# Second cross attention of a perceiver block, worked per head with keys on partitions and merged with its query stage

## What was changed

- The first stage projects the keys of layer 0 alone; layer 1's centring of key weights moves to the cell stage.
- The causal stage takes on the 16 extra keys of layer 1 (their projection, norm and layout).
- The experts' loop gets, per turn, one tile of 128 layer-1 keys: a plain float32 product of 512 columns over two chunks of the contraction and a one-row product that adds the bias, and a copy out. Expert weights have four slots instead of six, three filled ahead instead of four, and the loads of layer 1 join the queue of this stage.
- `query1_block`, the second `attend_block` and the first part of `linear_block` become one stage. Keys lie on partitions, 128 to a tile; normed keys are turned; scores are plain float32 products of a tile with a block-diagonal layout of 4 heads by 64 queries; one maximum per query and head is taken over the tiles, turned, spread and subtracted; exponentials are weighed with the values per head on 32-column tiles of PE. POOL scales the keys and adds up the exponentials.
- Two weights of the linear stage (`l1a_wq`, `l1a_wo`) are loaded in that stage and no longer before it.

```diff
 IC, IR = 4, I // 4
-SLOTS, EARLY = 6, 4
...
                 for t in range(KT):
                     pe.wait_ge(ctx_split, t // 2 + 1)
-                    for g in list(range(NG)) + [NG]:
+                    for g in range(NG):
                         if t == 0:
-
-                            if g < NG:
-                                pe.wait_ge(odd_split if g % 2 else even_split, g // 2 + 1)
-                            else:
-                                pe.wait_ge(w1_split, 1)
-                        if g < NG:
-
-                            wait(pe, squared, NG * (t - 1) + g + 1)
-                            out, done = psum[:, g, :], keys_done
-                        else:
-
-                            wait(pe, biased, t - 1)
-                            out, done = psum1[:, t % 2, :], keys1_done
+                            pe.wait_ge(odd_split if g % 2 else even_split, g // 2 + 1)
+                        n = NG * t + g
+                        wait(pe, squared, n - KB + 1)
                         pairs = []
                         for c in range(CC):
                             pairs += split_pairs([x[:, c, t * P:(t + 1) * P] for x in (b["ctxT_hi"], b["ctxT_lo"])],
                                                  [x[:, c, g * 512:(g + 1) * 512] for x in (wh, wl)])
-                        products(pe, out, pairs).then_inc(done, 1)
+                        products(pe, psum[:, n % KB, :], pairs).then_inc(keys_done, 1)
...
+
+                k.arrived(dve, "l1x_wk", "l1x_bk")
+                wk = b["l1x_wk"][:].rearrange("p c (h d) -> p c h d", d=HD1)
+                bk = b["l1x_bk"][:].rearrange("p (h d) -> p h d", d=HD1)
+                mean = b["l1x_wk_mean"]
+                nv.tensor_reduce(mean[:, 0:CC], wk, AX.X, ALU.add)
+                link(dve, nv.tensor_reduce(mean[0:1, CC], bk, AX.X, ALU.add))
+                nv.tensor_scalar(mean[0:1, CC], mean[0:1, CC], 1.0 / HD1, None, ALU.mult)
+                link(dve, nv.tensor_scalar(mean[:, 0:CC], mean[:, 0:CC], 1.0 / HD1, None, ALU.mult))
+                for c in range(CC):
+                    nv.tensor_tensor(wk[:, c], wk[:, c], mean[:, c].unsqueeze(2).to_broadcast([P, H, HD1]), ALU.subtract)
+                nv.tensor_tensor(bk, bk, mean[0:1, CC].unsqueeze(2).to_broadcast([1, H, HD1]), ALU.subtract)
+
...
+                products(pe, ps_r[0:DCA, 2, :], [(b["l1x_ctx_dca"][:, c, :], b["l1x_wdk"][:, c, :]) for c in range(CC)]).then_inc(dca_done, 1)
                 pe.wait_ge(xn_ready, 1)
...
+                k.arrived(dve, "l1x_bk_dca", "l1x_norm_vecs")
+                dve.wait_ge(dca_done, 1)
+                link(dve, nv.tensor_tensor(key[:], ps_r[0:DCA, 2, :], b["l1x_bk_dca"][:], ALU.add))
+                dve.sem_inc(dca_read, 1)
+                centre_heads(k, dve, kh, key_tmp, b["l1x_key_small"], 1e-6)
+                scale_heads(k, dve, kh, b["l1x_key_small"])
+                link(dve, nv.tensor_tensor(kh, kh, kd_w, ALU.mult))
+                nv.tensor_tensor(kh, kh, kd_b, ALU.add).then_inc(dca_ready, 1)
+
                 for n, (first, last) in enumerate(parts):
...
 
                 part(2)
-                part(3)
+                k.load(sp, "ctxT1", k.dram["ctxT"])
+                for e in range(EARLY, SLOTS):
+                    load_expert(k, sp, e)
                 for e in range(SLOTS, E):
-                    part(e - 2)
-
+
+                    part(e - 1)
                     sp.wait_ge(down_done, e - SLOTS + 1)
                     load_expert(k, sp, e)
-                for i in range(E - 2, PARTS):
-                    part(i)
-                for name in ("l1x_ctx_dca", "l1x_vecs", "l1x_norm_vecs", "l1x_wdk", "l1x_wq"):
+                part(E - 1)
+                for name in ("l1x_ctx_rep", "l1x_wdv", "l1x_wv", "l1x_own", "l1x_v_biases", "l1x_wq", "l1x_bq"):
                     k.load(sp, name)
 
...
+                def keys(t):
+                    if t == 0:
+                        k.arrived(pe, "ctxT1")
+                        pe.wait_ge(route_shifted, 1)
+                    wait(pe, keys_stored, t)
+                    products(pe, ps_l[:], [(b["ctxT1"][:, c, t * P:(t + 1) * P], b["l1x_wk"][:, c, :]) for c in range(CC)]
+                             + [(b["ones"][0:1, :].to_broadcast([1, P]), b["l1x_bk"][:])]).then_inc(keys_done, 1)
 
...
 
             @block.vector
...
...
+                    pool.wait_ge(rk_ready, 1)
+                    view = keys[:, t:t + 2, :].rearrange("p t (h d) -> p (t h) d", d=HD1)
+                    ng.tensor_tensor(view, view, rk[:, 0, t:t + 2, :].rearrange("p t h -> p (t h)").unsqueeze(2).to_broadcast([P, 2 * H, HD1]),
+                                     ALU.mult).then_inc(normed, 1)
...
+                def value_rows(t):
+                    wait(pe, v_stored, t - 1)
+                    products(pe, ps[:, t % 2, :], [(b["ctxT1"][:, c, cut(t)], b["l1x_wv"][:, c, :]) for c in range(CC)]).then_inc(v_done, 1)
...
+                        wait(pe, copied, i - 1)
+                    else:
+                        wait(pe, copied, n - 1 if i < 2 else KT + i - 3)
+                    for c in range(2):
+                        last = pe.matmul(slot(half, i)[:, c * 256:(c + 1) * 256], keyT[:, 2 * half + c, cut(t)],
+                                         rows[:, 2 * half + c].rearrange("p j n -> p (j n)"), start=True, stop=True)
+                    last.then_inc(scores_done, 1)
+
...
+                def weigh(half, i):
+                    t = order[i]
+                    pe.wait_ge(exp_done, half * KT + i + 1)
+                    for c in range(2):
+                        for j in range(4):
+                            h = 8 * half + 4 * c + j
+                            last = pe.matmul(out_banks[half][HD1 * j:HD1 * (j + 1), c, 0:T], values[:, t, h * HD1:(h + 1) * HD1],
+                                             in_heads(z[:, half, t, :])[:, c, j], start=(i == 0), stop=(i == KT - 1), tile_position=(0, HD1 * j))
+                    if i == KT - 1:
+                        last.then_inc(values_done, 1)
...
+                k.arrived(pe, "l1x_ctx_rep", "l1x_wdv", "l1x_wv")
+                products(pe, ps_dca, [(b["l1x_ctx_rep"][:, c].rearrange("p h n -> p (h n)"), b["l1x_wdv"][:, c, :]) for c in range(CC)]).then_inc(dv_done, 1)
+                value_rows(0)
+                value_rows(1)
...
+                for t in range(3, KT):
+                    value_rows(t)
...
+                turn_keys(1)
...
+                pe.wait_ge(rows_ready, 1)
+                for i in range(KT):
+                    scores(0, i)
+                    if i + 2 < KT:
+                        turn_keys(i + 2)
...
+                for i in range(KT):
+                    scores(1, i)
+                    if i == 1:
+                        turn_max(0)
...
+                weigh(0, 0)
+                turn_max(1)
+                for i in range(1, KT):
+                    weigh(0, i)
+                for i in range(last_early):
+                    weigh(1, i)
+                add_up(0)
+                for i in range(last_early, KT):
+                    weigh(1, i)
+                add_up(1)
...
+                activation(squares[:, quads[0], :], keys[:, quads[0], :], ACT.Square).then_inc(squared, 1)
+                store_values(0)
+                activation(squares[:, quads[1], :], keys[:, quads[1], :], ACT.Square).then_inc(squared, 1)
...
+                store_keys(0)
+                store_keys(1)
+                for i in range(KT):
+                    copy_scores(0, i)
+                    if i + 2 < KT:
+                        store_keys(i + 2)
...
+                for i in range(KT):
+                    copy_scores(1, i)
...
+                for half in range(2):
+                    for i in range(KT):
+                        act.wait_ge(lowered, half * KT + i + 1)
+                        activation(z[:, half, order[i], :], z[:, half, order[i], :], ACT.Exp, scale=HD1 ** -0.5).then_inc(exp_done, 1)
...
+                    if order[i] == 0:
+                        link(dve, nv.memset(z[0:DCA, half, 0, :], LOWEST))
+                    nv.tensor_tensor(zmax[:, half, :], z[:, half, order[i], :], before, ALU.max).then_inc(maxed, 1)
...
+                def lower(half, i):
+                    if i == 0:
+                        dve.wait_ge(spread, half + 1)
+                    nv.tensor_tensor(z[:, half, order[i], :], z[:, half, order[i], :], ps_max[half], ALU.subtract).then_inc(lowered, 1)
...
+                for n, quad in enumerate(quads):
+                    dve.wait_ge(squared, n + 1)
+                    link(dve, nv.tensor_reduce(ss[:, quad, :], squares[:, quad, :].rearrange("p t (h d) -> p t h d", d=HD1), AX.X, ALU.add))
+                link(dve, nv.tensor_scalar(ss[:], ss[:], 1.0 / HD1, 1e-6, ALU.mult, ALU.add))
+                rsqrt(k, dve, rk[:, 0], ss[:], rk[:, 1])
+                dve.sem_inc(rk_ready, 1)
...
```

(108 more changed lines are left out.)

461 lines of the change are left out of this document (201 added, 260 removed).

## The computation

```python
# x (64, 512) per core; y = context (1024, 256); H = 16 heads, HD = 32, DCA = 16, SCALE = HD ** -0.5
k_dca, v_dca = split(y[-16:] @ Wkv_dca + bkv_dca); k_dca = _ln(k_dca, kn_dca_w, kn_dca_b)   # per head
q = _ln((x @ Wq + bq).reshape(b, s1, H, HD), qn_w, qn_b)
kv = concatenate([y_main @ Wk + bk, y_main @ Wv + bv], axis=-1).reshape(b, s2, H, 2 * HD)   # y_main: 1008 rows
k = _ln(kv[..., :HD], kn_w, kn_b); v = kv[..., HD:]
ctx = _attn(q, k, v) + _attn(q, k_dca, v_dca)          # softmax(q k^T * SCALE) v, per head
x = x + ctx @ Wo + bo
# layer 0 uses the same context: k = rmsnorm(y @ Wk0) with H = 16 heads of 128
```

## Where the time went without the edit

| what | value |
|---|---|
| time, median of 2 runs | 542.75 us (541.52 to 543.99) |
| the profiled execution: its own time, span of its slowest core | 544.35 us, 542.6 us |
| spans of the eight cores | 522.5 to 542.6 us |
| busy, share of the span: PE, DVE, ACT, POOL | 70%, 57%, 35%, 11% |
| HBM read | 72.92 MB |

### One profiled run, no edit

The page is one execution under the profiler, slowest core; times in us unless marked ns, Lnnn a source line. Parts: engine busy times, 40 slices in busy tenths (PEclk is TensorE's granted clock), DMA queues, the critical chain, the costliest instruction groups (busy, mean ns, idle before and its releaser), DMA issues. The chain is left out here.

```text
span 542.6 us, 6053 instructions; the slowest of 8 cores (522.5 to 542.6 us)
## 1 busy us (share of the span) xinstructions
PE 377.7 (70%) x2280; PEld 265.5 (49%) x2280; DVE 308.0 (57%) x606; ACT 189.0 (35%) x301; POOL 60.8 (11%) x42
## 2 busy tenths in 40 slices
PE   1699995999988564664964468576067999857223
PEld 1475774678876332234532244342045788734112
DVE  3962768365641223256173799775964666443565
ACT  3343463354541020121024368473143555411030
POOL 1300030200000001020050243220602000000000
PEclk9999999699999796695668598766657999997665
DMA  7990000999006800999976098504007600020000
GB/s 202 310 313 17 2 0 0 301 305 324 3 1 191 281 0 0 313 298 270 264 214 209 11 293 255 225 1 183 14 1 272 257 2 0 1 69 0 1 1 10
DMA packets 11349, 73.44 MB, mean 135 GB/s; under 512 B 2088, under 2 KB 3624, under 8 KB 6136
## 3 DMA queue, kind: packets, MB, share of 16 engines
q1 hardware_dynamic: 11320, 73.06, 42.6%
HBM read 72.92 MB, written 0.13 MB: 135 GB/s over the span
## 5 line engine op out<-in xcount | busy, mean ns | idle before, releaser
L380 PE MATMUL ps_keys<-sb_kn_w_hi,sb_ctxT_hi 128*128 128x512 f32 x80 | 33.8, 422 | 15.4 <-DVE sb_kn_w_lo L467 12.1
L818 PE MATMUL ps_att_mean<-sb_ctxK_hi,sb_att_pT_hi 128*128 128x256 f32 x128 | 37.5, 293 | 3.4 <-DVE sb_att_pT_lo L872 3.4
L1442 DVE SCALAR_TENSOR_TENSOR sb_l1f_part_q<-sb_l1f_part,sb_l1f_part_top 128x2048 bf16<-128x2048 f32 x8 | 36.2, 4526 | 1.5 <-ACT sb_l1f_part L1409 1.5
L818 PE MATMUL ps_att_mean<-sb_ctxK_hi,sb_att_pT_lo 128*128 128x256 f32 x128 | 36.0, 281 | 0.0
L818 PE MATMUL ps_att_mean<-sb_ctxK_lo,sb_att_pT_hi 128*128 128x256 f32 x128 | 36.0, 281 | 0.0
L1339 POOL TENSOR_TENSOR sb_l1f_part<-sb_l1f_part,sb_l1f_part_inverse 128x2048 f32<-128x2048 f32 x8 | 29.1, 3638 | 51.0 <-DVE sb_l1f_part_top L1065 51.0
L380 PE MATMUL ps_keys<-sb_kn_w_hi,sb_ctxT_lo 128*128 128x512 f32 x80 | 32.5, 407 | 0.0
L380 PE MATMUL ps_keys<-sb_kn_w_lo,sb_ctxT_hi 128*128 128x512 f32 x80 | 32.3, 404 | 0.0
L380 PE MATMUL ps_att_scores<-sb_ctxT_hi,sb_rows_hi 128*128 128x512 f32 (+1 forms) x64 | 28.8, 450 | 3.2 <-DVE sb_att_z L891 1.6
L673 DVE TENSOR_REDUCE sb_kn_ss<-sb_kn_squares 128x4 f32<-128x512 f32 x32 | 21.0, 680 | 15.8 <-ACT sb_kn_squares L590 15.7
L872 DVE TENSOR_TENSOR sb_att_pT_lo<-ps_att_pT,sb_att_pT_hi 128x512 fp32r<-128x512 f32 x32 | 20.6, 685 | 15.8 <-ACT sb_att_pT_hi L835 15.8
(11 more groups left out here) (442 smaller groups left out, 826.4 us busy)
## 6 DMA issues: line engine op xcount, KB each, us to landing
sb_l0f_up<-in_l0f_up SPq DMA_DIRECT2D x6, 1408.0 KB, 31.8
sb_l1f_part<-in_l1f_w SPq DMA_DIRECT2D x8, 1024.0 KB, 13.3
sb_l0f_wqk<-in_l0f_wqk SPq DMA_DIRECT2D x1, 5120.0 KB, 20.5
sb_l0f_down<-in_l0f_down SPq DMA_DIRECT2D x6, 704.0 KB
sb_l0x_wq<-in_l0x_wq SPq DMA_DIRECT2D x1, 4096.0 KB, 21.5
sb_l0x_wo<-in_l0x_wo SPq DMA_DIRECT2D x1, 4096.0 KB, 22.7
sb_l0a_w_gate<-in_l0a_w_gate SPq DMA_DIRECT2D x1, 4096.0 KB, 36.3
sb_l0f_wo<-in_l0f_wo SPq DMA_DIRECT2D x1, 4096.0 KB, 17.6
```

The lines of the kernel that those rows point to most:

```text
L380: last = pe.matmul(out, lhsT, rhs, start=(n == 0), stop=(n == len(pairs) - 1))
L818: last = pe.matmul(ps_c[:, 0:C], lhsT, rhs, start=(t == 0 and i == 0), stop=(t == KT - 1 and i == len(pairs) - 1))
L1442: nv.scalar_tensor_tensor(in_blocks(quant[i % 2][:]), in_blocks(part_of(i)[:]), -127.0, over(tops[i % 2][:]), ALU.add, ALU.mult).then_inc( ...
```

## Forecast, written ahead of the run

PE was taken to bound the first stage and DVE the experts' stage; layer 1's attention was summed from its parts. 542.75 - 11 (first stage) + 5 (experts) - 42 (attention) = 495 us, range 481 to 511.

## Measured

The edit saved 8.0% of the run time.

After the change the kernel takes 498.81 us (median; 495.96 to 517.95), the kernel before on the same chips 541.45 us (537.65 to 543.99). The ratio is 0.9203, with a 95% interval of 0.9175 to 0.923, so 42.6 us less. A few executions of a kernel, such as the 517.95 us here, run with a lower granted clock on the cores of one die and are left out of the ratio. The prediction was 495 us. The profiled execution took 498.78 us; its slowest core is core 1, with a span of 497.1 us (before: core 0, 542.6 us). Where the slowest core saved its 45.5 us of span is found from the stages' marks in both traces: the norm at the start of a stage, or the first scores.

What follows compares the result with a forecast made beforehand.

Steps and rivals of the forecast that it cites:

- The attention stage: 42 us less were forecast: Layer 1's cross attention, 110.8 us before, was to take 69 us in its new form, 42 us less.
- From the start to the first scores 29 us were forecast: New attention stage: query chain, PE's value rows and turned keys let scores begin about 29 us after the start.
- Sixteen score tiles and their maxima: 19 us were forecast: New attention stage: sixteen score tiles, ACT copying each in 0.60 us, turned keys between, about 19 us.
- The sixteen subtractions, to the last exponential behind them: 13 us were forecast: New attention stage: DVE's sixteen subtractions at 0.69 us and the second maximum, 13 us.
- The last sums and the join: 5 us were forecast: End of the new attention stage: last exponentials, sums and the join, 5 us.
- The 3 us set aside for new waits: New attention stage: an allowance of 3 us for new waits, within its 69 us.
- The first stage: 11 us less were forecast: First stage: removing the fifth column group's 48 matmuls from PE's path, with DVE's freed work, saves 11 us.
- The forecast had 9.4 us for them: First stage: 48 matmuls of the fifth column group at about 0.20 us, all on PE's path, 9.4 us.
- the 1.6 us for everything else: First stage: the part of the 11 us saving beyond the matmuls, counted for DVE's freed work.
- The experts' stage: 5 us more were forecast: Experts' stage: DVE is the limit; new key products and added loads together lengthen it by 5 us.
- PE's new products mostly fit: Experts' stage: 6 key matmuls a turn, up to 6.3 us, about half at full clock, mostly fit PE's idle time.
- as long as the stage itself: Experts' stage: nearly 20 MB of loads at 244 GB/s take some 80 us, as long as the stage.

## Looking back

### Why the prediction was nearly right, and which of its terms were not

**The main cause.** The kernel became 42.6 us faster chiefly because layer 1's cross attention was bound by TensorE and the change took most of that work away. In the old stage PE was busy 36.00 us of 36 at full clock in the midst of the eight steps, 7.4 to 7.6 us each, on products of high and low parts in three passes. In the kernel before with those products cut to one pass, and nothing else changed, the stage fell from 111.5 to 94.0 us in the median of the cores and the kernel by 18.6 us (ratio 0.9657). The changed kernel goes further, to 81.2 us. The query chain of DVE now runs beside PE's value rows: with five of the eight value tiles moved behind it, the stage took 12 to 14 us longer at a like clock. The two figures aren't parts of one sum, since the second holds a loss of clock that the kernel before may have had as well; how the 12.8 us beyond the 17.5 are shared out between the overlap and the new form of the attention stays open.

**The attention stage: 42 us less were forecast, 34.7 came.** The mechanism was right and the sizes were off, and in two of four parts:

- From the start to the first scores 29 us were forecast, with no row behind them, and 29.4 measured. That it fitted is partly luck. POOL scales the keys there, and DVE's operations beside it slow down. The timeline of core 1 after:

```profile
372.90 7.88 POOL L1554 TENSOR_TENSOR sb_l1x_keys<-sb_l1x_keys,sb_l1x_rk 128x1024 f32<-128x1024 f32 x4 [13.60 <-DVEq L1778]
...
373.37 0.42 DVE L1483 TENSOR_REDUCE sb_l1x_small<-sb_l1x_q 128x8 f32<-128x256 f32 x1
...
374.88 2.09 DVE L1485 TENSOR_TENSOR sb_l1x_q<-sb_l1x_q,sb_l1x_small 128x256 f32<-128x256 f32 x1
377.00 2.02 DVE L1486 TENSOR_TENSOR sb_l1x_tmp<-sb_l1x_q 128x256 f32<-128x256 f32 x1
```

  The reduction, with one operand, keeps its 0.42 us; the multiplications beside the same POOL instruction take 2.09 and 2.02 us, for a tile whose addition out of PSUM took 0.42 us just before. The Trainium skill, "SBUF — State Buffer", section "Who interferes with whom", says that a DVE instruction with two inputs in SBUF and a GpSimd instruction that reads SBUF contend for a pair of ports that only one of them holds at a time. The trace agrees, with these numbers.
- Sixteen score tiles and their maxima: 19 us were forecast, 24.4 measured. In the first half a tile takes 1.3 us, not ACT's 0.60 us alone: PE has no gap there, since it also turns keys (0.60 us for four turns, 1.03 us for four score products, overlapping a little). In the middle there is a hole: the scores of the next tile stand behind the turned maximum on PE's queue.

```profile
401.97 0.68 DVE L1750 TENSOR_REDUCE sb_l1x_top<-ps_l1x 128x4 f32<-128x512 f32 x1
...
402.70 1.16 PE L1597 MATMUL ps_l1x<-sb_ident,sb_l1x_top 128*128 128x128 f32 x8 [1.12 <-DVE sb_l1x_top L1750]
...
403.70 1.89 PE L1584 MATMUL ps_l1x<-sb_l1x_rows_apart,sb_l1x_keyT 128*128 128x256 f32 x8
...
404.76 0.60 ACT L1696 ACTIVATE sb_l1x_z<-ps_l1x 128x512 f32<-128x512 f32 x1 [3.44 <-PE ps_l1x L1584]
```

- The sixteen subtractions, to the last exponential behind them: 13 us were forecast, 12.6 measured.
- The last sums and the join: 5 us were forecast, 9.6 measured. The sums run on POOL and DVE. POOL's additions take 1.3 to 1.7 us each, and DVE's two beside them 2.36 us, where the one before took 0.68; PE's last sums wait for these.

```profile
425.53 1.28 POOL L1561 TENSOR_TENSOR sb_l1x_zmax<-sb_l1x_z 128x512 f32<-128x512 f32 x1
...
426.95 3.13 POOL L1561 TENSOR_TENSOR sb_l1x_zmax<-sb_l1x_zmax,sb_l1x_z 128x512 f32<-128x512 f32 x2
...
428.28 0.68 DVE L1820 TENSOR_TENSOR sb_l1x_late_sum<-sb_l1x_z 128x512 f32<-128x512 f32 x1
429.07 2.36 DVE L1820 TENSOR_TENSOR sb_l1x_late_sum<-sb_l1x_late_sum,sb_l1x_z 128x512 f32<-128x512 f32 x2
...
431.57 0.47 PE L1619 MATMUL ps_l1x<-sb_l1x_zmax,sb_ones 128*32 128x64 f32 x8 [3.77 <-DVE sb_l1x_late_sum L1820]
```

  The 3 us set aside for new waits, against some 10 us of misses in these two parts, was the term that was too small.

**The first stage: 11 us less were forecast, 16.4 came.** That it runs on PE alone was right: with the 48 products put back alone it took 9.7 us more, in the median of the cores. The forecast had 9.4 us for them (48 x 0.20 is 9.6; 20 us over 102 gives the 9.4). The trace starts one every 0.228 us, which would be 10.9 us; the count of 102 in 20 us holds shorter matmuls too. Either way this size was nearly right. The one that was off is the 1.6 us for everything else: the fifth group's preparation and tail, which weren't put back, account for the other 6.7 us of the 16.4. In the kernel before, PE stood 2.4 us near the start for DVE's split of layer 1's weights and then went at half pace for a while:

```profile
23.26 0.50 PE L380 MATMUL ps_keys<-sb_kn_w_hi,sb_ctxT_hi 128*128 128x512 f32 x1 [2.38 <-DVE sb_kn_w_lo L662]
```

That is some 4 us with the slower matmuls behind it, and after the last of the keys the stage had 8.1 us to go before and has 6.2 now, on the slowest cores. The two weren't tried apart. A split that an engine waits for once at the start belongs to the price of the products that need it.

**The experts' stage: 5 us more were forecast; 3.0 came on the slowest core, 9.6 in the median of the cores.** The term came near only by the way in which the cores lay. Before, four cores (0, 3, 5, 7) stood 9.9 to 15.2 us in this stage for parts of the last MLP's weights, and the other four 0.5 to 2.4 us. The stage took 92.1 to 99.4 us on the first four and 82.7 to 86.0 us on the others. DVE's wait for the parts on core 0 and on core 1 of the kernel before:

```profile
DVE sb_l1f_part_top L1061 <- DMA sb_l1f_part<-in_l1f_w: 15.2, 2, 11.7
```

```profile
DVE sb_l1f_part_top L1061 <- DMA sb_l1f_part<-in_l1f_w: 0.5, 1, 0.5
```

After the change, with loads in this stage's queue that used to be ahead of it, all eight cores stand there for 10.6 to 14.3 us, and the stage takes 96.3 to 102.8 us on every one. The slowest core had paid most of this price already. That is also why the spans, 522.5 to 542.6 us before, lie closer now, 488.5 to 497.1 us. That PE's new products mostly fit was right at full clock. With three eighths of the experts' bytes left out, the two cores whose granted clock was 1.00 through the loop took 85.0 and 86.3 us, new products and all, and the four cores of the kernel before that hardly waited took 82.7 to 86.0 us without them; the changed kernel with its full loads took 96.3 to 102.8 us, in an execution in which no core stood at 0.81. So it is the loads that lengthened the stage in the measured result. The forecast had them in view, as long as the stage itself, and gave them and PE 5 us together; the stage became 9.6 us longer in the median. In other executions most cores stood at a granted clock of 0.81, and there PE was busy 20.00 us of every 20 and held the stage at 95 to 97 us with lighter loads, and at 95 to 100 us with the full ones.

**What was left out.** The stages behind the join were taken to be unchanged; they took 2.8 us longer. Of this 1.7 us is the output product right behind the join, on a PE that has had little to do for 9.6 us (granted clock 0.50). In the median of the cores the stages behind the join took 2.0 us longer, nearly all of it this product. Before and after:

```profile
482.83 1.95 PE L401 MATMUL ps_lin_x<-sb_l1x_wo,sb_l1x_heads 128*64 128x256 f32 x16 [0.69 <-DVE sb_l1x_heads L1789]
```

```profile
434.73 3.68 PE L390 MATMUL ps_lin_x<-sb_l1x_wo,sb_l1x_heads 128*64 128x256 f32 x16 [2.05 <-PEq L1540]
```

The 16.4 us of the first stage and the 34.7 us of the attention stage miss their forecasts by 5.4 us to one side and 7.3 us to the other, so the total of 495 us, 4 us from the 498.81 us measured, owes a good part of its nearness to two errors that cancelled.

### What to carry to other kernels

Take each stage's price from the engine that has no gap in it, and count what waits there as well as what works: the products removed from the first stage were worth 9.7 us, their preparation and tail another 6.7. When a stage is freed of its one limit, its new length is the sum of its parts' own limits and of the turning points between them, where every engine waits for one reduction; set aside for these what such a point costs in the trace (3 to 4 us each here), not a flat margin. Before work goes into the gaps of an engine, look at the second limit of that stage, and at the clock for which it holds: here lighter loads were worth 13 to 15 us on cores at full clock and nothing on cores at 0.81, and the slowest core sets the time.

### What the runs showed of the hardware that wasn't expected

- **The cores of one die had different clocks in one stretch.** With the lighter loads, PE was without a gap on cores 0 to 6 from 302 to 322 us, with a granted clock of 0.81 on cores 0 to 5 and of 1.00 on core 6 (and on core 7, whose PE was busy 18.83 of the 20 us). In the unchanged kernel beside it cores 4 and 5 had 1.00 over 282 to 302 us and the other six 0.81; with the fifth group's products put back cores 2, 3, 6 and 7 had 1.00 over 302 to 322 us and cores 0, 1 and 5 had 0.81. Each time the cores at 1.00 were whole pairs: 2 and 3, 4 and 5, or 6 and 7.
- **A stretch without work on PE makes the next one dear.** With the value tiles moved behind DVE's query chain PE did nothing for ten microseconds, at a granted clock of 0.56, and the clock was 0.55 over the ten that followed; the five tiles took 11.89 us, 2.4 us each, against 1.72 each in the changed kernel, where it was 1.00.
- **POOL slows DVE by up to five times**, 2.09 us for a multiplication that would take about 0.42 (an estimate: one of the same size took 0.42 us once POOL had ended). The quantising step of the experts' stage shows it too: 2.29 us alone, 5.27 us where POOL's scaling (3.64 us) ran beside it.
- **Equal loads reach the cores unequally, and in pairs.** In the kernel before, one core of each pair (0 of 0 and 1, 3 of 2 and 3, 5 of 4 and 5, 7 of 6 and 7) stood 9.9 to 15.2 us for weights and the other 0.5 to 2.4 us for the same ones. The first four had spans of 534.6 to 542.6 us, the others of 522.5 to 529.8 us. Why one of a pair is served later wasn't tried.
